# Logits of the first graph layer by four f32 matmuls from an f32 copy of the transposed tile

### Which function is being tuned?

```python
h = jnp.maximum(_layernorm(x, axis=-1), 0.0)
# layer 0
mx = jnp.einsum('nf,hfd->hnd', h, W)
s_i = jnp.einsum('hnd,hd->hn', mx, a_origin)
t_j = jnp.einsum('hnd,hd->hn', mx, a_dst)
logits = s_i[:, :, None] + t_j[:, None, :]
masked = jnp.where(adj[None] > 0, logits, neg_inf)
attn = jax.nn.softmax(masked, axis=-1)
x = x + einsum('hij,hjd->hid', attn, mx)      # heads side by side
# layer 1: q, k, v, masked softmax attention and output projection of relu(layernorm(x)), added to x
```

### What was edited?

The transposed tile is first copied from PSUM to SBUF as f32 (`hT32`). The high f16 half is made from this copy, and so is the low one. The logits come from four f32 matmuls of 8 columns, with `hT32` as weights and the f32 `wt` as moving data, one for each chunk of 128 rows of W. The eight logit columns leave `w16`, and the logits are no longer divided by W_SCALE.

```diff
--- before.py
+++ after.py
@@ -169,11 +169,10 @@
     CT = 4
     NC = NT // CT
     V = HG * dh
-    DH = D + H
     with ExitStack() as ctx:
         s = Scope(nc, ctx, "gv" if emx is not None else "gv_rows")
         w = s.sb("w", [P, DC, D], F32)
-        w16 = s.sb("w16", [P, 2, DC, DH], F16)
+        w16 = s.sb("w16", [P, 2, DC, D], F16)
         wprod = s.sb("wprod", [P, DC, D], F32)
         wt = s.sb("wt", [P, DC, H], F32)
         adst = s.sb("adst", [P, D], F32)
@@ -183,6 +182,7 @@
         shift = s.sb("shift", [P, NT], F32)
         h = s.sb("h", [P, 2, D], F32)
         hT = s.sb("hT", [P, 2, 2, D], F16)
+        hT32 = s.sb("hT32", [P, 2, D], F32)
         tmax = s.sb("tmax", [P, H], F32)
         tmax_all = s.sb("tmax_all", [P, H], F32)
         e_all = s.sb("e_all", [P, NT, H], F32)
@@ -209,6 +209,7 @@
         turned = s.sem("turned")
         hi_ready = s.sem("hi_ready")
         lo_ready = s.sem("lo_ready")
+        whole_ready = s.sem("whole_ready")
         projected = s.sem("projected")
         mx_copied = s.sem("mx_copied")
         t_done = s.sem("t_done")
@@ -288,7 +289,9 @@
             def high(t, k):
                 act.wait_ge(turned, t + 3)
                 act.wait_ge(projected, t + 1)
-                nc.scalar.activation(hT[:, k, 0, :], psT[:, k, :], ACT.Copy).then_inc(hi_ready, 1)
+                nc.scalar.activation(hT32[:, k, :], psT[:, k, :], ACT.Copy).then_inc(whole_ready, 1)
+                act.wait_ge(whole_ready, t + 1)
+                nc.scalar.activation(hT[:, k, 0, :], hT32[:, k, :], ACT.Copy).then_inc(hi_ready, 1)
 
             def exp(n):
 
@@ -326,7 +329,7 @@
 
             std(0)
             act.wait_ge(w_in, 16 * DC)
-            nc.scalar.activation(w16[:, 0, :, 0:D], w[:], ACT.Copy, scale=W_SCALE).then_inc(w_hi, 1)
+            nc.scalar.activation(w16[:, 0], w[:], ACT.Copy, scale=W_SCALE).then_inc(w_hi, 1)
             act.wait_ge(norm_ready, 1)
             relu_norm(0, 0)
             relu_norm(1, 1)
@@ -357,10 +360,12 @@
                         turn(t + 1, 1 - k)
                     pe.wait_ge(lo_ready, t + 3)
                     pe.wait_ge(mx_copied, t + 1)
-                    split_matmuls(nc, psM[:, k, :], [(hT[:, k, :, j * P:(j + 1) * P], w16[:, :, j, 0:D]) for j in range(DC)])
+                    split_matmuls(nc, psM[:, k, :], [(hT[:, k, :, j * P:(j + 1) * P], w16[:, :, j]) for j in range(DC)])
                     pe.wait_ge(w_ready, 2)
                     pe.wait_ge(t_done, t + 1)
-                    mm = split_matmuls(nc, psE[:, k, 0:H], [(hT[:, k, :, j * P:(j + 1) * P], w16[:, :, j, D:DH]) for j in range(DC)])
+                    pe.wait_ge(whole_ready, t + 1)
+                    for j in range(DC):
+                        mm = nc.tensor.matmul(psE[:, k, 0:H], hT32[:, k, j * P:(j + 1) * P], wt[:, j, :], start=j == 0, stop=j == DC - 1)
                     mm.then_inc(projected, 1)
 
             turn(0, 0)
@@ -397,7 +402,7 @@
 
             def low(t, k):
                 dve.wait_ge(hi_ready, t + 1)
-                nc.vector.tensor_tensor(hT[:, k, 1, :], psT[:, k, :], hT[:, k, 0, :], ALU.subtract).then_inc(lo_ready, 1)
+                nc.vector.tensor_tensor(hT[:, k, 1, :], hT32[:, k, :], hT[:, k, 0, :], ALU.subtract).then_inc(lo_ready, 1)
 
             def t_less_shift(n):
                 tc = ds(n * CT, CT)
@@ -453,7 +458,7 @@
                         if m == CT - 1 and before:
                             e_columns(n - 1)
                         dve.wait_ge(projected, t + 3)
-                        nc.vector.tensor_scalar(t_all[:, ds(t, 1), :], psE[:, k:k + 1, 0:H], 1.0 / W_SCALE, None, ALU.mult).then_inc(t_done, 1)
+                        nc.vector.tensor_copy(t_all[:, ds(t, 1), :], psE[:, k:k + 1, 0:H]).then_inc(t_done, 1)
                         if late and at == SPREAD - 1:
                             norms(2)
                         if first and kc == 0 and m == CT - 1 and emx is not None:
@@ -468,14 +473,12 @@
             first_norms(0)
 
             dve.wait_ge(w_hi, 1)
-            nc.vector.scalar_tensor_tensor(w16[:, 1, :, 0:D], w[:], W_SCALE, w16[:, 0, :, 0:D], ALU.mult, ALU.subtract).then_inc(w_ready, 1)
+            nc.vector.scalar_tensor_tensor(w16[:, 1], w[:], W_SCALE, w16[:, 0], ALU.mult, ALU.subtract).then_inc(w_ready, 1)
             low(0, 0)
             dve.wait_ge(adst_in, 16)
             link = Chain(dve, w_chain)
             link(nc.vector.tensor_tensor(wprod[:], w[:], adst[:].unsqueeze(1).broadcast_to([P, DC, D]), ALU.mult))
-            link(nc.vector.tensor_reduce(wt[:], wprod[:].rearrange("p c (h d) -> p c h d", h=H), op=ALU.add, axis=AX_X))
-            link(nc.vector.tensor_scalar(w16[:, 0, :, D:DH], wt[:], W_SCALE, None, ALU.mult))
-            nc.vector.scalar_tensor_tensor(w16[:, 1, :, D:DH], wt[:], W_SCALE, w16[:, 0, :, D:DH], ALU.mult, ALU.subtract).then_inc(w_ready, 1)
+            nc.vector.tensor_reduce(wt[:], wprod[:].rearrange("p c (h d) -> p c h d", h=H), op=ALU.add, axis=AX_X).then_inc(w_ready, 1)
             first_norms(1)
             chunk_pairs(dve, step)
             if emx is not None:
```

### What does the profiler show before the change?

One profiled execution on the slowest core, in us unless ns is written; L12 is line 12 of the kernel. 1 busy time (PEld: TensorE's weight loads), 2 busy tenths in 40 slices (PEclk: granted clock), 3 DMA queues, 4 the chain that ended last, 5 costly groups with the idle time before them and its releaser, 6 DMA issues. The chain is left out here.

```text
span 2848.5 us, 80313 instructions
## 1 busy us (share of the span) xinstructions
PE 2690.3 (94%) x33712; PEld 1787.7 (63%) x33712; DVE 2172.3 (76%) x3226; ACT 1963.6 (69%) x2552; POOL 64.2 (2%) x105
## 2 busy tenths in 40 slices
PE   5969999996999699999999999999999999999989
PEld 2548888884444256666666666666666666666644
DVE  5566777763333289999999999999999999999954
ACT  3632222223333289999999999999999999999931
POOL 0000000002000100000000000000000000000000
PEclk9989999997999899999999999999999999999999
DMA  4046666655332483463463464464464464434354
GB/s 136 0 157 246 251 257 250 250 214 168 122 107 93 124 201 106 109 161 99 117 160 97 115 154 107 103 160 114 102 158 116 102 155 118 101 98 111 88 209 151
DMA packets 155162, 404.86 MB, mean 142 GB/s; under 512 B 49056, under 2 KB 90016, under 8 KB 130272
## 3 DMA queue, kind: packets, MB, share of 16 engines
q1 hardware_dynamic: 141824, 352.97, 41.2%
q0 software_dynamic: 13024, 47.45, 7.0%
HBM read 316.41 MB, written 83.95 MB: 141 GB/s over the span
## 5 line engine op out<-in xcount | busy, mean ns | idle before, releaser
L1748 DVE TENSOR_TENSOR at_plo<-at_e,at_phi 128x1024 f16<-128x1024 f32 x1024 | 1254.7, 1225 | 109.9 <-ACT at_phi L1724 80.4
L1721 ACT ACTIVATE at_e<-at_psS 128x1024 f32<-128x1024 f32 x1024 | 1062.0, 1037 | 116.1 <-PE at_psS L1685 115.6
L1701 PE MATMUL at_psO<-at_v,at_phi 128*128 128x129 f16 x8192 | 785.2, 221 | 1.4 <-issue 0.8
L1703 PE MATMUL at_psO<-at_v,at_plo 128*128 128x65 f16 x8192 | 771.6, 193 | 0.8 <-issue 0.7
L1701 PEld LDWEIGHTS at_psO<-at_v,at_phi 128*128 128x128 f16 x8192 | 727.0, 97 | 70.7 <-issue 16.8
L1703 PEld LDWEIGHTS at_psO<-at_v,at_plo 128*128 128x128 f16 x8192 | 721.5, 98 | 54.7 <-issue 1.9
L1724 ACT ACTIVATE at_phi<-at_psS 128x640 f16<-128x640 f32 x1024 | 739.0, 722 | 0.0
L1685 PE MATMUL at_psS<-at_qa,at_ks 128*128 128x512 f16 x2048 | 531.8, 382 | 0.0
L595 PE MATMUL ga_psO<-l_emx,ga_colsT 128*128 128x260 f16 x4096 | 460.6, 273 | 1.4 <-DVE ga_colsT L643 1.4
L1672 PE MATMUL at_psS<-at_qb,at_ks 64*64 64x512 f16 x2048 | 405.6, 389 | 30.6 <-DMA at_kd<-k_high 28.6
L595 PEld LDWEIGHTS ga_psO<-l_emx,ga_colsT 128*128 128x128 bf16 x4096 | 394.7, 97 | 60.3 <-issue 1.7
(11 more groups left out here) (117 smaller groups left out, 1433.4 us busy)
## 6 DMA issues: line engine op xcount, KB each, us to landing
at_v<-v_parts SPq DMA_DIRECT2D x64, 1032.0 KB, 5.5
ga_rows<-in_adj SPq DMA_DIRECT2D x32, 2048.0 KB, 7.7
mask_tiles<-ga_mask SPq DMA_DIRECT2D x32, 1024.0 KB, 3.9
at_mask<-mask_tiles POOLq DMA_DIRECT2D x64, 512.0 KB, 20.4
at_ks<-k_high SPq DMA_DIRECT2D x64, 512.0 KB, 5.4
at_ks<-k_low SPq DMA_DIRECT2D x64, 512.0 KB, 7.0
at_kd<-k_high SPq DMA_DIRECT2D x64, 256.0 KB, 7.5
v_parts<-qkv_v SPq DMA_DIRECT2D x64, 129.0 KB, 2.0
```

What stands on the lines that cost most here:

```text
L1701: nc.tensor.matmul(o_cols, phi[:, g % PB, qc], v[:, k, kt * VC:(kt + 1) * VC], start=j == 0 and r == 0 and q % OB == 0, stop=False, skip_g ...
L1703: mm = nc.tensor.matmul(o_cols[:, 0:dh + 1], plo[:, g % PB, qc], v[:, k, kt * VC:kt * VC + dh + 1], start=False, stop=False, skip_group_ch ...
L1721: nc.scalar.activation(e[:, g % EB, :], psS[:, g % SLOTS, :], ACT.Exp, scale=scale / W_SCALE).then_inc(high_done, 1)
L1748: nc.vector.tensor_tensor(plo[:, g % PB, :], e[:, g % EB, :], phi[:, g % PB, :], ALU.subtract).then_inc(lo_done, 1)
```

### How fast was the old version?

| | |
|---|---|
| time, median of two runs | 2851.3 us (2851.17 to 2851.43) |
| the profiled execution's own time | 2850.05 us |
| its span | 2848.5 us |
| busy over the span | PE 2690.3 us, DVE 2172.3 us, ACT 1963.6 us |
| mean granted clock of TensorE | 0.979 of full speed |
| from 60 to 100 us: PE, DVE, ACT busy; granted clock | 34.19, 23.22, 24.82 us; 0.91 |
| from 100 to 140 us | 36.48, 21.38, 26.57 us; 1.00 |
| from 164 to 190 us, between the two stages | 2.07, 16.54, 2.27 us; 0.55 |

### Faster or slower?

Run time went up by 0.72%.

The changed kernel took 2871.1 us (median of two runs, 2870.2 to 2872.1) against 2851.3: a ratio of 1.0072 with a 95% interval of 1.0053 to 1.0092, or 19.8 us more. The forecast was 2873.

A forecast was written before the change was run, and what follows sets the result against it. It took the ScalarE and VectorE loop (to 4.25 us) and TensorE (to 4.3) as nearly level bounds on the first stage's tile. About 0.7 us a tile over 31 periods gave 22 us more, forecast 2873 us, range 2861 to 2896.

The forecast's parts named there:

- a loop through ScalarE and VectorE sets the tile, not TensorE: First stage, 32 tiles: at full clock one tile takes 3.65 us, set by this loop; TensorE needs nearly as much.
- the added copy lengthens this loop by about 0.6 us: First stage, between transpose and low half: a PSUM copy of about 0.59 us before the conversion, loop to 4.25 us.
- The term that was mis-sized is TensorE's: First stage's logits: twelve short matmuls go (0.45 us), four f32 ones come (about 1.2 us); TensorE's tile then takes 4.3.
- in the stretches of lower clock TensorE sets the pace: First stage at lower granted clock: only the f32 term counts, larger there, ScalarE's term partly hidden; total kept at 22 us.
- 31 periods at one price: First stage: loop and TensorE together add about 0.7 us a tile, over 31 periods 22 us.
- The following stage begins behind a barrier, so the loss is passed on whole: Stage after the changed one: it starts behind a barrier, so the first stage's whole loss reaches the kernel time.
- The strongest way to the other side: First stage: cheap f32 matmuls save TensorE 0.3 us a tile, copy fits ScalarE's 1.35 us wait; 10 us back, 2841; no separate chance.

### Why was the prediction right?

The main cause of the loss is the f32 copy on ScalarE, put in series with the conversion to f16: with this copy alone, and the logits still as twelve split matmuls, the kernel took 2871.9 us against 2851.6, the same 20 us as the whole change (2871.1). With the whole change and the copy moved to where ScalarE was idle it took 2855.8. Of the 19.8 us by which the stage's last logit matmul came later, 14.3 were lost from the tenth tile on, where the copy alone loses 14.0.

- That a loop through ScalarE and VectorE sets the tile, not TensorE, was right. One period was 3.65 us: evict the turned tile, take the low half, finish and weigh the tile four back, split it, copy `mx`, evict the next. After the change it was 4.32, and from the low half to the next eviction it took 3.04 us as before (3.03).
- That the added copy lengthens this loop by about 0.6 us, to 4.25, was right: the conversion starts 0.62 after the copy, and the whole loop grew by 0.67.
- The term that was mis-sized is TensorE's, on both sides. The prediction took the twelve split matmuls at their recorded 0.45 us and TensorE's tile before at 3.53, with 0.12 idle; from start to start they hold it 0.31, and the tile was 3.37. It put the four f32 matmuls at 0.8 to 2.0 us, about 1.2, and TensorE's tile at 4.3, level with the loop. Measured, they hold TensorE 0.81 us at full clock, the low end of its range, and the tile is 3.87. (The 0.105 us a load that it read off a transpose was no guide: an f32 matmul has two loads of 0.19.) So it was not a draw: TensorE had slack, about 0.45 us a tile in the changed kernel. Since the longer of two periods counts and not their sum, the error hardly reached the time: forecast 0.7 us a tile, measured 0.67 from tile 9 to 23 and 0.61 in the last eight.
- The rule of the longer period was tested from both sides. With the f32 matmuls absent and the serial copy present, tiles 9 to 23 took 63.69 us against 63.72. With them done twice, TensorE's tile rose to 4.76, above the loop, and 8.6 us came on top by the times (2879.8 against 2871.1), 12.3 by the ends of the stage in the traces (the traced execution was the longest), not the 26 of their full length.
- That in the stretches of lower clock TensorE sets the pace, and the f32 matmuls alone count there, dearer than elsewhere, was not what the traces show. TensorE did set the pace in some tiles, but these were the first ones, with the clock at 1.00 from 46 to 58 us, because no earlier tile had to be weighed yet: a tile took 3.37 us before, 3.37 with the copy alone and 3.88 with the whole change. The two stretches of lower clock held a projection each, of 3.8 to 5.2 us by the trace, and the four f32 matmuls behind them took the same 0.81 us as elsewhere.
- That 31 periods at one price came so near was therefore partly luck. In the first tiles another term was at work, 0.5 us a tile from the f32 matmuls, and it happens to lie near the loop's 0.6 to 0.7. Before the tenth tile the trace of the changed kernel is 5.3 us behind, where the forecast has about 6.
- "The following stage begins behind a barrier, so the loss is passed on whole" was right: the last logit matmul came 19.8 us later, the next stage's first matmul 19.6, its last 20.0, the time 19.8.
- The strongest way to the other side, that the copy would fit where ScalarE waits 1.35 us for VectorE and TensorE would save 0.3 us a tile, failed in both halves. The idle place is real: a copy put there, read by nothing, cost 1.45 us from the tenth tile on, against 14.0 in series. But the change put the copy ahead of the low half, and an idle stretch later in ScalarE's order can't hide an instruction that the loop waits for. And the f32 matmuls were dearer than the split ones, 0.81 against 0.31, so there was nothing to save.

The Trainium skill, "ScalarE: Activation LUTs", "What ACT_TABLE_LOAD costs", gives an activation with immediate scale and bias 186 ns plus 0.833 ns an element, which makes an estimate of 613 ns for 512; the trace has 590 for the copy out of PSUM and 630 for the conversion in SBUF, so it agrees within 4%.

Open: the kernel with the moved, unread copy took 4.5 us more than before, while its stage ended only 0.3 us later. Where the rest comes from in unchanged stages was not found.

### What carries over to other kernels?

Find the loop that sets a period before pricing an instruction: write down the starts of one period across the engines and follow who releases whom. An added instruction costs its length when it stands in that loop and next to nothing in an idle place of the same engine (20 us against 4 here, for the same 0.6 us a tile), so put side products such as an f32 copy behind the work that others wait for. Where two engines run side by side, compare their periods start to start, and take each engine's from a place where it never waits (twelve matmuls recorded at 0.45 us held TensorE 0.31): the longer one counts, and a change to the shorter one shows only by what it sticks out.

### What did the hardware show?

An f32 matmul of 8 columns with 128 x 128 weights appears as two loads of 192 ns and two matmuls, and four of them hold TensorE 0.81 us at full clock, from the first to the next turn, about 0.20 each; doubled to eight they hold it 1.70. Twelve f16 matmuls of the same shape hold it 0.31 when nothing waits, about 0.026 each, although their records add up to 0.45. So replacing three f16 matmuls by one f32 cost 2.6 times as much here, although there are fewer instructions. The rows of the changed kernel, the stage's stretch (count, ns min/median/max, first and last start):

```profile
L368 PEld LDWEIGHTS gv_psE<-gv_wt,gv_hT x256: 186/192/192, 34.2 to 181.1; 128*128 128x128 f32 x128
L368 PE MATMUL gv_psE<-gv_wt,gv_hT x256: 172/256/256, 34.3 to 181.2; 128*128 128x8 f32 x128
```

The Trainium skill, "FP8 and Floating Point Precision", "TensorE Precision Notes", gives true f32 as four passes through the array. The trace shows two loads and two matmuls for each, and no run here tells what goes on inside them. The Trainium skill, "TensorE: Matmul & The Clock Gate", "Weight-path perf modes — Fast Weight Load (FWL) and DoubleRow", says that fast weight load is for types other than f32; the trace agrees in direction, with loads of 192 ns in the f32 matmuls and 141 in the f32 transposes (medians) against 96 in f16.

Two activations in a row, the second waiting for the first by a semaphore, start 0.62 us apart (91.43 and 92.05 in the changed kernel; the first is 0.59 us long). Without a wait between them an activation starts about 0.1 us before the record of the one ahead ends: 0.48 apart for 0.58 (95.27 and 95.75). Making a pair dependent thus cost some 0.14 us beside its length.
